# Two attention layers over 64 graphs: head scores as stacked split products, made twice, the second time turned and less their minimum

### What is the reference?

```python
q = (src @ Wq + bq).reshape(B, N, h, dh).transpose(0, 2, 1, 3)
k = (src @ Wk + bk).reshape(B, N, h, dh).transpose(0, 2, 1, 3)
scores = jnp.einsum('bhid,bhjd->bhij', q, k) / np.sqrt(dh)
attn = jax.nn.softmax(scores, axis=-1)
out = jnp.zeros_like(q)
for r in range(4):
    v_r = (src @ Wv[r] + bv[r]).reshape(B, N, h, dh).transpose(0, 2, 1, 3)
    mask = (adj_matrix == r)[:, None]
    out = out + jnp.einsum('bhij,bhjd->bhid', attn * mask, v_r)
attn_out = out.transpose(0, 2, 1, 3).reshape(B, N, D) @ Wo + bo
```

### Which lines change?

Q and K are kept as high and low parts (`qk_parts`). SyncE copies them, four heads at a time, into `stack`, so that three blocks of 32 rows hold the three pairs of a split product, and one product over 96 rows gives a head's scores. These are used for the minimum and the sum only (`act_sum` writes the exponentials over the scores). The minima are split, transposed, and copied into two more rows of the stack, against rows of -1. A second product over 98 rows, its sides exchanged, gives the turned scores less their minimum, and ScalarE makes the probabilities from these (`act_prob`). Q and K now lie in banks 2 and 3 of `ps1`. `masked` holds one group of four heads instead of two. The bodies of all engines have a new order, SyncE's included, and there is one step more at the end, for the tail of the last graph (`old`).

```diff
+        qk_parts = sb("qk_parts", [P, 2, 2, C, N], f32r)
+        ONES = 3 * DH
+        stack = sb("stack", [P, 2, SK], f32r)
+        least_cols = sb("least_cols", [P, P], f32r)
+        least_rows = sb("least_rows", [2 * HG * C, P], f32r)
...
+        def sp_stack(sp, g, hg):
+            sp.wait_ge(*(qk_lo_set(g, 4) if hg == 0 else sT_done(g, 2)))
+            for block, (q, k) in enumerate(((0, 0), (0, 1), (1, 0))):
+                for h in range(HG):
+                    rows = slice(h * DH, (h + 1) * DH)
+                    src = value(qk_parts)[rows, :, :, hg, :].rearrange("p b e n -> p (b e) n")[:, q:2 + k + 1:2 + k - q, :]
+                    sp.dma_start(value(stack)[block * DH:(block + 1) * DH, :, h * N:(h + 1) * N],
+                                 src).then_inc(stack_in[hg].sem, 16)
+        def sp_least(sp, g, hg):
+            sp.wait_ge(*least_rows_set(g, hg + 1))
+            for e in range(2):
+                sp.dma_start(value(stack)[ONES + e:ONES + e + 1, 0, 0:HG * N].rearrange("p (r n) -> p r n", n=P),
+                             value(least_rows)[e * HG * C:(e + 1) * HG * C, :]).then_inc(least_in.sem, 16)
...
-                    last = nc.tensor.matmul(ps1[:, h, i * N:(i + 1) * N], qk[rows, 0, hg, nodes(i)],
-                                            qk[rows, 1, hg, :], start=True, stop=True)
+                    last = nc.tensor.matmul(ps1[:, h, i * N:(i + 1) * N], stacked(0, ONES, h, i),
+                                            stacked(1, ONES, h), start=True, stop=True)
...
-        def pe_prob_turn(pe, g, hg, m):
+        def pe_least_turn(pe, g, hg):
+            pe.wait_ge(*least_lo_set(g, hg + 1))
+            pe.wait_ge(*s_sum_set(g, 2 * hg * HG + C))
+            nc.tensor.transpose(ps1[:, 0, 0:P], value(least_cols), ident[:]).then_inc(least_turned.sem, 1)
+        def pe_scores_turned(pe, g, hg, m):
+            if m == 0:
+                pe.wait_ge(*least_in(g, 32 * (hg + 1)))
+            pe.wait_ge(*s_sum_set(g, (2 * hg + m + 1) * HG))
             for h in (2 * m, 2 * m + 1):
-                        last = nc.tensor.transpose(ps1[:, h, j * N + i * P:j * N + (i + 1) * P],
-                                                   prob[hg][:, h, i, nodes(j)], ident[:])
+                for j in range(C):
+                    last = nc.tensor.matmul(ps1[:, h, j * N:(j + 1) * N], stacked(1, ONES + 2, h, j),
+                                            stacked(0, ONES + 2, h), start=True, stop=True)
...
+        def act_sum(act, g, hg, m):
+                    act.activation(ps1[:, h, i * N:(i + 1) * N], ps1[:, h, i * N:(i + 1) * N], ACT.Exp,
+                                   bias=s_least[:, col:col + 1], scale=-1.0,
+                                   accum_out=s_sum[:, col:col + 1]).then_inc(s_sum_set.sem, 1)
         def act_prob(act, g, hg, m):
+            act.activation(prob[hg][:, 2 * m:2 * m + 2, :, :].rearrange("p h c n -> p h (c n)"),
+                           ps1[:, 2 * m:2 * m + 2, :], ACT.Exp, scale=-1.0).then_inc(probT_set.sem, 1)
-        def act_prob_turned(act, g, hg, m):
...
+        def dve_qk_lo(dve, g):
+                    dve.scalar_tensor_tensor(out=qk_parts[:, b, 1, c, :], in0=ps1[:, 2 + b, c * N:(c + 1) * N],
+                                             scalar=qk_bias[:, b, c:c + 1], in1=value(qk_parts[:, b, 0, c, :]),
+                                             op0=ALU.add, op1=ALU.subtract).then_inc(qk_lo_set.sem, 1)
+        def dve_least_parts(dve, g, hg):
+            dve.tensor_copy(least_cols[:, 0:HG * C], cols).then_inc(least_hi_set.sem, 1)
+            dve.tensor_tensor(least_cols[:, HG * C:2 * HG * C], cols, value(least_cols[:, 0:HG * C]), ALU.subtract).then_inc(least_lo_set.sem, 1)
+        def dve_least_rows(dve, g, hg):
+            dve.tensor_copy(least_rows[:], ps1[0:2 * HG * C, 0, 0:P]).then_inc(least_rows_set.sem, 1)
```

More of the change, by code:

```diff
@@ L226, in adj_seq_kernel @@
         gate_t, gate_p = event("gate_t", 0), event("gate_p", 0)
[L227 removed]
+        qk_done, qk_set, qk_lo_set = event("qk_done", 2), event("qk_set", 4), event("qk_lo_set", 4)
+        BLOCKS = 3 * HG
+        stack_in = [event(f"stack_in{hg}", 16 * BLOCKS) for hg in range(2)]
         v_done, v_set = event("v_done", 2), event("v_set", 2)
         v_more_done, v_more_set = event("v_more_done", 2), event("v_more_set", 2)
[L230 to L232 removed]
+        s_done, s_least_set = event("s_done", 4), event("s_least_set", 4)
+        s_sum_set = event("s_sum_set", 4 * HG)
+        least_hi_set, least_lo_set = event("least_hi_set", 2), event("least_lo_set", 2)
+        least_turned, least_rows_set = event("least_turned", 2), event("least_rows_set", 2)
+        least_in = event("least_in", 64)
+        sT_done, probT_set = event("sT_done", 4), event("probT_set", 4)
         s_rec_set, rec_wide_set = event("s_rec_set", 4), event("rec_wide_set", 2)
[L234 to L235 removed]
         masked_set, masked_more_set = event("masked_set", 4), event("masked_more_set", 4 * XR)
@@ L241, in adj_seq_kernel, with sp_features @@
         stored = event("stored", 16)
-        def sp_features(sp, g):
+        def sp_features(sp, g, setup=False):
+            if first(g) != setup:
+                return
             if not isinstance(g, int) or g > 0:
@@ L247, in sp_features, with sp_edges0 @@
             sp.dma_start(xT_in[:], xT[g].rearrange("(k p) n -> p k n", p=P)).then_inc(xT_loaded.sem, 16)
-        def sp_edges0(sp, g):
+        def sp_edges0(sp, g, setup=False):
+            if first(g) != setup:
+                return
             if not isinstance(g, int) or g > 0:
@@ L252, in sp_edges0, with sp_nodes @@
             sp.dma_start(adj0_in[:], adjT[g].rearrange("(k p) n -> p k n", p=P)).then_inc(adj0_loaded.sem, 16)
-        def sp_nodes(sp, g):
+        def sp_nodes(sp, g, setup=False):
+            if first(g) != setup:
+                return
             if not isinstance(g, int) or g > 0:
@@ L274, in sp_store, with sp_body @@
             sp.dma_start(out[g].rearrange("(k p) n -> p k n", p=P), norm[3][:]).then_inc(stored.sem, 16)
-        def sp_body(sp, t, gat, att1, ff1):
+        def sp_body(sp, t, nxt, gat, ff0, att1, ff1, old):
+            a, b, c, d, e, f = t + 1, t, t + 2, t - 1, t + 3, t - 2
+            if att1:
+                sp_edges1(sp, b)
+            if nxt:
+                sp_features(sp, e)
+            if att1:
+                sp_least(sp, b, 0)
+                sp_stack(sp, b, 1)
+                sp_reach(sp, b)
             if gat:
-                sp_features(sp, t + 3)
-                sp_edges0(sp, t + 3)
-                sp_nodes(sp, t + 3)
+                sp_nodes(sp, c)
             if att1:
[L283 to L286, removed]
+                sp_least(sp, b, 1)
+            if nxt:
+                sp_edges0(sp, e)
+            if old:
+                sp_store(sp, f)
+            if ff0:
+                sp_stack(sp, a, 0)
+            pass
         def product(ps_out, left, right, first, last):
@@ L421, in pe_qk @@
                     for k in range(C):
-                        last = product(ps1[:, b, c * N:(c + 1) * N], cut(w, k, nodes(c)), cut(hT[1], k),
+                        last = product(ps1[:, 2 + b, c * N:(c + 1) * N], cut(w, k, nodes(c)), cut(hT[1], k),
                                        k == 0, k == C - 1)
@@ L462, in pe_v_more @@
                 pe.sem_inc(v_more_done.sem, 2)
[L464 to L476, removed]
-                    last = nc.tensor.matmul(ps1[:, h, i * N:(i + 1) * N], qk[rows, 0, hg, nodes(i)],
-                                            qk[rows, 1, hg, :], start=True, stop=True)
-            last.then_inc(s_done.sem, 1)
@@ L481, in pe_prob_turn, with stacked @@
-        def pe_prob_turn(pe, g, hg, m):
-            for h in (2 * m, 2 * m + 1):
[L483 to L486, removed]
-                        last = nc.tensor.transpose(ps1[:, h, j * N + i * P:j * N + (i + 1) * P],
-                                                   prob[hg][:, h, i, nodes(j)], ident[:])
-                last.then_inc(prob_turned.sem, 1)
+        def stacked(side, rows, h, c=None):
+            at = h * N if c is None else h * N + c * P
+            return stack[0:rows, side, at:at + (N if c is None else P)]
@@ new lines, in pe_scores @@
+        def pe_scores(pe, g, hg, m):
+            if m == 0:
+                pe.wait_ge(*stack_in[hg](g, 16 * BLOCKS))
+            if hg == 1:
+                pe.wait_ge(*probT_set(g, m + 1))
+            elif m == 0 and (not isinstance(g, int) or g > 1):
+                pe.wait_ge(*hid_set[1](g - 2, UC))
+            for h in (2 * m, 2 * m + 1):
+                for i in range(C):
+                    last = nc.tensor.matmul(ps1[:, h, i * N:(i + 1) * N], stacked(0, ONES, h, i),
+                                            stacked(1, ONES, h), start=True, stop=True)
+            last.then_inc(s_done.sem, 1)
@@ L555, in pe_body @@
             if att1:
[L556 to L558 removed]
```

(172 more changed lines are left out.)

295 lines of the change are left out of this document (127 added, 168 removed).

### What did one profiled run look like?

The page is one execution under the profiler, slowest core; times in us unless marked ns, Lnnn a source line. Parts: engine busy times, 40 slices in busy tenths (PEclk is TensorE's granted clock), DMA queues, the critical chain, the costliest instruction groups (busy, mean ns, idle before and its releaser), DMA issues.

```text
span 3098.5 us, 78637 instructions
## 1 busy us (share of the span) xinstructions
PE 3011.6 (97%) x26980; PEld 2705.9 (87%) x26980; DVE 2245.4 (72%) x4975; ACT 2427.6 (78%) x6218; POOL 1885.4 (61%) x1747
## 2 busy tenths in 40 slices
PE   6899999999999999999999999999999999999996
PEld 5788988988988988988888888888888889889885
DVE  5677777777777777777777777777777777777763
ACT  3688888788788778878878878878878888887874
POOL 3356666666666666665665665665665665666664
PEclk9999999999999999999999999999999999999998
DMA  3000010010010010100100100100100100100100
GB/s 145 25 29 27 24 34 27 24 34 27 24 34 20 30 30 20 34 30 21 34 27 24 34 27 24 34 27 24 34 27 24 34 27 24 34 27 24 34 12 15
DMA packets 101943, 93.54 MB, mean 30 GB/s; under 512 B 14736, under 2 KB 101008, under 8 KB 101776
## 3 DMA queue, kind: packets, MB, share of 16 engines
q1 hardware_dynamic: 101904, 93.00, 9.6%
HBM read 76.17 MB, written 16.78 MB: 30 GB/s over the span
## 4 chain that ended last, share of the span: by engine, by line
PE 86%; DVE 6%; issue 3%; ACT 3%; POOL 1%; DVEq 0%; DMA 0%; POOLq 0%; SPq 0%; ACTq 0%
PE ps_f L291 11%; PE ps_f L293 10%; PE ps_f L292 10%; PE ps_ao L497 8%; PE ps L291 5%; PE ps L292 5%; PE ps L293 5%; PE ps L477 4%; PE ps L487 4%; PE ps_ao L544 4%; PE ps_g L293 3%; PE ps_g L292 3%; PE ps_g L291 3%; ACT norm L701 2%; PE ps_ao L291 2%
## 5 line engine op out<-in xcount | busy, mean ns | idle before, releaser
L1046 POOL TENSOR_TENSOR hid_lo<-hid_full,hid_hi 128x512 fp32r<-128x512 f32 x512 | 692.0, 1355 | 364.5 <-ACT hid_hi L664 345.6
L1023 POOL TENSOR_TENSOR rstd<-vareps,neg_half 128x2 f32<-128x2 f32 x256 | 217.8, 851 | 612.1 <-DVE vareps L836 612.1
L291 PE MATMUL ps_f<-down_w_hi,hid_hi 128*128 128x256 f32 x2048 | 588.4, 287 | 1.2 <-POOL hid_lo L1046 1.1
L292 PE MATMUL ps_f<-down_w_lo,hid_hi 128*128 128x256 f32 x2048 | 570.5, 279 | 0.0
L293 PE MATMUL ps_f<-down_w_hi,hid_lo 128*128 128x256 f32 x2048 | 569.9, 278 | 0.0
L681 ACT ACTIVATE prob<-ps,s_least 128x256 f32<-128x256 f32 x1024 | 468.7, 488 | 6.2 <-DVE s_least L884 5.3
L291 PEld LDWEIGHTS ps_f<-down_w_hi,hid_hi 128*128 128x128 f32 x2048 | 385.5, 188 | 23.3 <-issue 19.9
L884 DVE TENSOR_REDUCE s_least<-ps 128x4 f32<-128x1024 f32 x256 | 309.8, 1210 | 120.1 <-PE ps L477 120.0
L293 PEld LDWEIGHTS ps_f<-down_w_hi,hid_lo 128*128 128x128 f32 x2048 | 388.3, 190 | 0.0
L292 PEld LDWEIGHTS ps_f<-down_w_lo,hid_hi 128*128 128x128 f32 x2048 | 385.8, 188 | 0.0
L664 ACT ACTIVATE hid_hi<-hid_full 128x512 fp32r<-128x512 f32 x512 | 323.7, 632 | 16.2
(11 more groups left out here) (161 smaller groups left out, 9572.1 us busy)
## 6 DMA issues: line engine op xcount, KB each, us to landing
adj_in<-adj_keys SPq DMA_DIRECT2D x128, 256.0 KB, 2.8
xT_in<-x_features SPq DMA_DIRECT2D x64, 256.0 KB, 2.7
norm<-x_nodes SPq DMA_DIRECT2D x64, 256.0 KB, 2.7
out_nodes<-norm SPq DMA_DIRECT2D x64, 256.0 KB, 2.1
row_vectors<-all_row_vectors SPq DMA_DIRECT2D x1, 1536.0 KB, 10.8
raw_up<-L_w_ff SPq DMA_DIRECT2D x1, 1024.0 KB, 8.6
raw_down<-L_w_ff SPq DMA_DIRECT2D x1, 1024.0 KB, 10.9
raw_v<-L_Wv SPq DMA_DIRECT2D x4, 256.0 KB, 9.7
```

The lines of the kernel that those rows point to most:

```text
L291: nc.tensor.matmul(ps_out, left[0], right[0], start=first, stop=False)
L292: nc.tensor.matmul(ps_out, left[0], right[1], start=False, stop=False)
L1046: pool.tensor_tensor(hid[1][:, 2 * m:2 * m + 2, :], hid_full[:, 2 * m:2 * m + 2, :], value(hid[0][:, 2 * m:2 * m + 2, :]), ALU.subtract).t ...
```

### How fast was the old version?

| | |
|---|---|
| median of 3 runs | 3102.17 us (3101.47 to 3102.88) |
| profiled execution, its span | 3098.5 us |
| PE busy | 3011.6 us (97%), 26980 instructions |
| PE weight loads busy | 2705.9 us (87%) |
| DVE busy | 2245.4 us (72%), 4975 instructions |
| ACT busy | 2427.6 us (78%), 6218 instructions |
| POOL busy | 1885.4 us (61%) |
| chain that ended last | PE 86%, DVE 6%, issue 3%, ACT 3% |
| ACT copies of turned probabilities, 128x512 | 593 ns each, 512 of them |
| ACT exponentials of the scores, 128x256 | 488 ns each, and 221 ns to read the sum |
| low part of turned nodes on DVE, 128x512 | 687 ns each |
| loads of 256 KB | 2.7 to 2.8 us from issue to landing |
| longest wait of PE, 1500 to 1547 us | 0.2 us |
| DMA | 93.54 MB, 101943 packets, mean 30 GB/s |

### What did the forecast say?

TensorE was taken to bound the kernel: 5.3 and 0.6 us removed less 3.6 and 0.4 us added gave 1.9 us a graph, about 120 us; after allowances for waits and ramp, 2995 us, range 2940 to 3075.

### Faster or slower?

The edit cost 16.9% of the run time.

| | before | after |
|---|---|---|
| median | 3102.53 us (3101.47 to 3103.49, 4 runs) | 3626.23 us (3624.28 to 3632.49, 4 runs) |
| ratio to before | | 1.1692, 95% interval 1.1675 to 1.1708 |
| span of the profiled execution | 3098.5 us | 3630.7 us |

What follows compares the result with a forecast made beforehand.

Steps and rivals of the forecast that it cites:

- TensorE bounds the kernel, and what it does less is gained: Whole kernel, middle of the run: TensorE busy 991.1 of 1000 us; ScalarE (805) and VectorE (744) can take more work.
- 1.9 us of products less a graph: TensorE's scores and transposes: 5.3 and 0.6 us removed, 3.6 and 0.4 us added, net 1.9 us a graph, 4%.
- Twelve copies need perhaps 5 us, against 6 to 10 us of products between: Copies between Q/K and the scores: twelve need perhaps 5 us, with 6 to 10 us of other products laid between.
- 0.2 us a graph for what may still wait, and nothing for the clock: Allowance for waits from the copies and the minima: 0.2 us a graph; no term for a lower clock.
- VectorE has room for 2.5 us more: VectorE gets four low parts and a few small operations, some 2.5 us, stays under 85% and does not become the bound.
- The minima: a short wait in some graphs: Transpose, copy and transfer of the minima need about 2.5 us against 2.7 us of products: a short wait in some graphs.
- The strongest way to the other side: TensorE waits 2 us or more at each stack, 3170 us: SyncE's queue issues 24 copies and 4 minima too slowly; about 3170 us; slower by over 0.2% had chance 0.10.
- the 120 us saved: Net saving of TensorE's products over the whole run, from 1.9 us a graph: about 120 us in all.
- A few us for a longer ramp: Allowance for a longer ramp of the run, outside the steady graphs: a few us.

### Why was the prediction wrong?

The main cause: in the changed kernel TensorE waits twice a graph for operands that come late, the stacked copies of Q and K and the low part of the graph attention weights, 4.9 us together, and behind most of these waits TensorE runs for some 3.5 us at half clock, 3.3 us a graph by the mean clock of 0.94. That makes a graph 54.42 us long in place of 46.80. With eleven of twelve copies left out and GpSimd's order changed, and TensorE's work the same, the kernel took 3218.7 us, and 407 of the 524 us that the change had cost were gone.

- **TensorE bounds the kernel, and what it does less is gained.** Right for the kernel before (991 of 1000 us busy). After, it is busy for 895 us of 1000 at a mean clock of 0.94. The gain from fewer products needs a TensorE that never waits, and the change lengthens the paths that feed it.
- **1.9 us of products less a graph.** Too much. TensorE is busy 46.40 us a graph before and 48.70 after; less the 3.3 us of low clock that is about 45.4, an estimate of 1.0 us saved. A measurement says less: with eleven of twelve copies left out and GpSimd's order changed, the clock is 1.00, and TensorE is busy for 46.04 us a graph where it was for 46.38, 0.3 us less. Eight of the stacked products for the minimum take 1.03 to 1.14 us where I had 0.9; what the rest went into was not tried. That kernel also waits 1.6 us a graph in five short waits, where there were 0.4 us before, so a graph took 47.90 us, 1.1 more than before.
- **Twelve copies need perhaps 5 us, against 6 to 10 us of products between.** This is the step that failed. I had sized the landing and not the issue. One queue issues them one after another, 0.64 us each, and the last lands 2.0 us after its issue begins: 9.3 us against 7.3 us of products at the second stack. With one copy of the twelve made and all else the same, the kernel took 3409.56 us, 217 us less. With all copies but a second stack, so that they start earlier, it took 3463.69 us. The bytes cost nothing that shows, their issue does. The Trainium skill, "DMA: Bandwidth & Descriptors", section "Issuing engines are not separate DMA queues", calls the sequencer's time to initiate a DMA usually small relative to the DMA. For one copy the trace agrees, 0.60 us beside a landing of 2.0 us; twelve in a row, 7.7 us, outweigh that landing nearly four times.
- **0.2 us a graph for what may still wait, and nothing for the clock.** TensorE's idle time rose from 0.40 to 5.72 us a graph, and the low clock behind the waits, a term that the sum does not have, cost another 3.3 us.
- **VectorE has room for 2.5 us more.** True of its share (752 of 1000 us busy) and beside the point: this is the second step that failed, as the sum put nothing down for slower operations. Its four operations on the attention weights took 5.2 us with GpSimd running beside them. With GpSimd's work moved into a stretch where it was idle, their medians fell from 1197 and 1392 ns to 355 and 482 ns, and the time by 140 us, to 3485.81 us. The prediction asked whether an engine was full, and not which of its operations now lies next to which of another engine, on a path to TensorE that the new order had made shorter. The low part reads two tiles of SBUF. The Trainium skill, "GPSIMD Engine Reference", section "1. Specifications", says that GpSimd shares its SBUF interfaces with VectorE and that instructions with two SBUF inputs contend; with this the trace agrees, 1392 against 482 ns. The high part, which reads one tile, slowed as well.
- **The minima: a short wait in some graphs.** Right, 0.3 us, though in every graph.
- **The strongest way to the other side: TensorE waits 2 us or more at each stack, 3170 us.** The right mechanism with a tenth of the chances, and priced too low even by its own figures: two waits of 2 us a graph are 256 us over 64 graphs, on top of some 2980 us with the 120 us saved, so about 3240 us and not 3170. In the changed kernel the second stack was late by 1.9 us in every graph and the first in some; but that came with a low clock behind it, and with a second wait of like size that I had not looked for.
- **A few us for a longer ramp.** 45 us. The mean clock is 0.67 in the first 150 us, where it was 0.95 before. How much of it is the one more step was not tried; the copies are likely a small part, since with one copy of twelve from the second graph on, and GpSimd's order changed, the ramp was still 40 us longer than before.

Moving the second mix of the graph attention later in TensorE's order, the mend that looks simplest, made the kernel slower, 3749.94 us: TensorE then waited 5.0 us a graph for the norm behind the mix. What is left open: whether an order exists in which the stacked products gain. No run was under the kernel before.

### What carries over to other kernels?

When a change puts small copies between two products of the engine that bounds the kernel, price the issue first: the copies of one queue come one after another, here 0.64 us each, before the landing. A saving of 1 us on a full engine is worth less than a wait of 2 us on it, since 4.9 us of waits a graph came here with 3.3 us of low clock on top. And after a reordering, ask for each operation that feeds the full engine what runs beside it on the other engines, not only how busy its own engine is.

### What did the runs show of the hardware?

- A copy of 64 KB within SBUF takes 0.60 us of SyncE's queue to issue, one of 256 KB from HBM 0.38 us, and one of 4 KB into a single row 0.7 us (two in 1.43 us). The time to issue doesn't follow the bytes.
- Most waits of 1.6 to 2.7 us on TensorE were followed by about 3.5 us at the lower level of the clock in the changed kernel (11 of 13 in 300 us), but only 4 of 12 with GpSimd's order changed, where the waits were 1.9 to 2.2 us, and 5 of 6 with a second stack on top of that, where they were 2.1 to 2.2 us. What decides it stays open. Where no wait in the steady stretch was over 0.5 us, the clock was 1.00. The Trainium skill, "TensorE: Matmul & The Clock Gate", section "HAM oscillation — how this bites in real kernels", describes a kernel that falls back to the low clock at every wait for a transfer; this trace agrees in part, 0.50 behind most.
- The same multiply of 128x256 on VectorE takes 355 ns with GpSimd's work moved away and 1197 ns beside it, the one with two tiles of SBUF as inputs 482 and 1392 ns (medians).
